# Two transformer layers on one core: copies and splits on ScalarE, six single PSUM banks, heads one by one, expert weights behind the first keys

**Profiler page.** One profiled execution on the slowest core, in us unless ns is written; L12 is line 12 of the kernel. 1 busy time (PEld: TensorE's weight loads), 2 busy tenths in 40 slices (PEclk: granted clock), 3 DMA queues, 4 the chain that ended last, 5 costly groups with the idle time before them and its releaser, 6 DMA issues. The chain is left out here.

```text
span 808.4 us, 12077 instructions
## 1 busy us (share of the span) xinstructions
PE 668.4 (83%) x4472; PEld 334.0 (41%) x4472; DVE 537.4 (66%) x1127; ACT 270.1 (33%) x373; POOL 284.5 (35%) x283
## 2 busy tenths in 40 slices
PE   2238759748798699998899998968889979998996
PEld 2112212221134344434444464644555546665553
DVE  2539846854557577687664389759768767868554
ACT  0210138203353034452355513422532521522221
POOL 3532003101121243315444464145554422444453
PEclk9855559955698799999999999989999998999999
DMA  5486010500005220003231000653381171021120
GB/s 110 130 189 143 1 45 2 79 5 1 1 0 96 75 57 1 1 8 80 86 63 54 27 27 13 123 120 90 95 163 34 46 158 42 28 57 40 54 64 14
DMA packets 33167, 48.89 MB, mean 60 GB/s; under 512 B 5456, under 2 KB 20824, under 8 KB 31512
## 3 DMA queue, kind: packets, MB, share of 16 engines
q1 hardware_dynamic: 33108, 48.11, 25.9%
HBM read 40.13 MB, written 7.87 MB: 59 GB/s over the span
## 5 line engine op out<-in xcount | busy, mean ns | idle before, releaser
L753 POOL TENSOR_TENSOR hid_w<-hid,cw_all 128x512 f32<-128x512 f32 x128 | 167.5, 1310 | 210.4 <-DVE hid L1039 148.3
L917 DVE TENSOR_REDUCE M<-mb 128x2 f32<-128x768 f32 (+1 forms) x112 | 121.9, 1089 | 68.3 <-PE mb L1129 66.7
L1250 PE MATMUL y_ps<-hid_w,w_dn 128*128 128x512 f32 x272 | 148.7, 631 | 20.0 <-POOL hid_w L753 19.2
L798 ACT ACTIVATE probs<-eb 128x1024 f32<-128x1024 f32 (+1 forms) x112 | 102.8, 918 | 138.0 <-PE eb L1157 137.9
L1082 PE MATMUL gu<-h_hi,w_hi 128*128 128x512 f32 x248 | 141.9, 572 | 6.8 <-DVE hid L1039 3.6
L824 ACT ACTIVATE silu<-gu 128x512 f32<-128x512 f32 x120 | 71.6, 597 | 220.2 <-PE gu L1084 185.4
L1030 DVE SCALAR_TENSOR_TENSOR silu<-silu,gu 128x512 f32<-128x512 f32 x120 | 82.0, 684 | 69.2 <-ACT silu L824 68.2
L732 POOL TENSOR_SCALAR_AFFINE_SELECT probs<-probs 128x512 f32<-128x512 f32 x64 | 41.4, 646 | 185.4 <-ACT probs L798 185.4
L1039 DVE TENSOR_TENSOR hid<-silu,gu 128x512 f32<-128x512 f32 x120 | 81.8, 682 | 34.9 <-PE gu L1084 26.4
L1084 PE MATMUL gu<-h_hi,w_lo 128*128 128x512 f32 x248 | 99.8, 403 | 0.0
L1083 PE MATMUL gu<-h_lo,w_hi 128*128 128x512 f32 x248 | 99.8, 402 | 0.0
(11 more groups left out here) (145 smaller groups left out, 774.3 us busy)
## 6 DMA issues: line engine op xcount, KB each, us to landing
cw_all<-cw_dram SPq DMA_DIRECT2D x64, 256.0 KB, 3.5
w_raw<-wexp SPq DMA_DIRECT2D x17, 256.0 KB, 4.4
qs<-q_dram SPq DMA_DIRECT2D x32, 128.0 KB
q_dram<-q_parts SPq DMA_DIRECT2D x16, 192.0 KB, 2.8
k_dram<-k_parts SPq DMA_DIRECT2D x16, 192.0 KB, 3.3
ks<-k_dram SPq DMA_DIRECT2D x16, 192.0 KB
w_dn<-wexp SPq DMA_DIRECT2D x17, 128.0 KB, 2.8
qs<-q_dram SPq DMA_DIRECT2D x32, 64.0 KB
```

The source lines that it names most:

```text
L753: pool.tensor_tensor(hid_w[:, unit(j, n) % HOLD, :], hid[:, n % 2, :], cw_all[:, i % RING, :], ALU.mult).then_inc(f_hw, 1)
L798: act.activation(prob[:, i % 2, 2 * two:2 * two + 2, lo:hi], pair_of("scores", n, j)[:, :, lo:hi], ACT.Exp, scale=SCALE).then_inc(taking(" ...
L917: dve.reduce_max(M[:, t, pair, :], pair_of("max", n, j)[:, :, lo:hi], AX.X).then_inc(taking("max", n, j), 1)
L1250: pe.matmul(y_ps[:], w_dn[:, e, D * c:D * c + D], hid_w[:, unit(j, n) % HOLD, :], start=n == 0, stop=n == UNITS[l] - 1).then_inc(f_dn, 1)
```

**Timings so far.**

| quantity | value |
|---|---|
| median of 3 runs | 803.95 us (803.37 to 804.56) |
| the profiled execution's own time | 810.16 us |
| its span | 808.4 us |
| TensorE matmuls busy | 668.4 us, 83% |
| VectorE busy | 537.4 us, 66% |
| ScalarE busy | 270.1 us, 33% |
| GpSimd busy | 284.5 us, 35% |
| mean granted TensorE clock | 0.885 |

**Computes.**

```python
for layer in (0, 1):
    h = layernorm(x) * (1 + ca) + sa
    x = x + ga * attention(h)      # 16 heads of 8; layer 0: keys within 256 of the query
                                   # layer 1: windows of 64 with stride 32, first 512 rows kept
    h = layernorm(x) * (1 + cb) + sb
    x = x + gb * experts(h)        # 8 experts of hidden size 256, top 2 of the router,
                                   # softmax over the two; layer 0 has a shared expert besides
# an expert: (silu(h @ w1) * (h @ w3)) @ w2
# ga, gb: sign kept, size at least 0.25
```

**Patch.**

- From VectorE to ScalarE go the normalised rows (xh, r_xh, now scale and shift of an activation, with two small additional GpSimd steps), the copies oT, mT, cwT and h_hi, and two of the four steps of each split; q and k become steps of their own.
- The gate products leave VectorE: GpSimd multiplies the gate into the output weights (fold), and ScalarE applies the other gate while it copies y out of PSUM, by a transposed gate made in the setup.
- The eight small picks of the router become two operations.
- PSUM is six single banks, and the scheduler gives a free one to any step that fills PSUM; max and scores work on one head (layer 0) or one half (layer 1) at a time, and may run up to three ahead of their takers. out_T works on one tile at a time.
- The load of the first expert weights comes behind the load of the first keys.
- The cost and priority tables of the scheduler are changed, and with them the order of the steps; the scheduler counts the bytes of transfers too.

```diff
-N_MAX = [T * PAIRS, T]
-N_EXP = [GROUPS * T, T]
-N_SCORE = [2 * N_EXP[0], N_EXP[1]]
+N_MAX = [T * HEADS, 2 * T]
+N_PV = [GROUPS * T, T]
+N_SCORE = [4 * N_PV[0], 2 * N_PV[1]]
+BANKS = 6
+LEAD = 3
 
...
-SOONER = dict(start=[-70, -1, 17, -5, -1, 0, -1, -1],
-              max=[-10, 3, 0, 0, 1, 0, 0, 92],
-              exp=[32, 46, 0, 0, 0, -19, 1, 0],
...
+SOONER = dict(start=[41, 9, 39, -215, -248, -111, -147, -32],
+              max=[5, 20, 150, 41, -69, -57, -59, -36],
+              exp=[23, 137, -78, -1, -37, -45, -44, -84],
...
-            add(("w_load", k, j), weights("w_load", k - 1), weights("w_lo", k - 2),
+            add(("w_load", k, j), weights("w_load", k - 1) or ("k_load", 0, 0), weights("w_lo", k - 2),
...
-        buffer = buffer_of(*s)
-        if buffer is not None:
-            holder[buffer] = s
-        for buffer, held in list(holder.items()):
-            if s[1:] == held[1:] and s[0] == TAKERS[held[0]][-1]:
-                del holder[buffer]
-                emptied[buffer] = t + cost[s] + 0.1
+        if s[0] in TAKERS:
+
+            k = max((k for k in banks if banks[k] <= t), key=lambda k: (banks[k], k))
+            del banks[k]
+            holds[s] = bank[s] = k
+        for name, takers in TAKERS.items():
...
-        mb = ps("mb", [P, 2, SEQ])
-        eb = ps("eb", [P, 2, SEQ])
+
+
+        room = [ps(f"room{k}", [P, SEQ]) for k in range(BANKS)]
         side = ps("side", [P, SEQ])
-        gu = ps("gu", [P, 2, SEQ])
...
-                    pool.wait_ge(s_var, j + 1)
+                    pool.tensor_scalar(shift_a[:, 0, :], mv_a[:, :, 0], -1.0, None, ALU.mult).then_inc(s_var, 1)
+                    pool.wait_ge(s_var, upto(j, TWO, 1))
+                    if j:
+                        pool.wait_ge(s_xh, upto(j, FOUR, 0))
                     pool.tensor_tensor(rstd_a[:], var_a[:], minus_half[:], ALU.pow).then_inc(s_rstd, 1)
+                    pool.wait_ge(s_var, upto(j, TWO, 2))
+                    pool.wait_ge(s_rstd, j + 1)
+                    pool.tensor_tensor(shift_a[:, 1, :], shift_a[:, 0, :], rstd_a[:], ALU.mult).then_inc(s_shift, 1)
                 elif name == "bias":
...
+                elif name == "fold":
+                    if j == 0:
+                        pool.wait_ge(s_w, N_W)
+                        pool.wait_ge(s_gl, 16)
+                    else:
+                        wait_filled(pool, "project", 0, j - 1)
+                    pool.tensor_tensor(wo_gated[:], wo_sb[l][:], gate[:, b, l, :], ALU.mult).then_inc(s_fold, 1)
...
-                if name == "hT":
+                if name == "xh":
+                    act.wait_ge(s_shift, j + 1)
+                    if j:
+                        wait_filled(act, "xT", 0, j - 1)
+                    for t in range(T):
+                        act.activation(xh_a[:, t, :], X[:, b, t, :], ACT.Identity, bias=shift_a[:, 1, t:t + 1],
+                                       scale=rstd_a[:, t:t + 1]).then_inc(s_xh, 1)
...
+                elif name in ("q_hi", "k_hi"):
+                    w = name[0]
+                    parts, at, bias, stored = (q_parts, 2, bq_sb, s_qw) if w == "q" else (k_parts, 0, bk_sb, s_kw)
                     if j == 0:
                         act.wait_ge(s_w0, N_W0)
                     else:
-                        act.wait_ge(s_qsp, upto(j, FOUR, 0))
-                        act.wait_ge(s_ksp, upto(j, FOUR, 0))
-                    wait_filled(act, "qk", 0, j)
-                    act.activation(qf[:], mb[:, 0, :], ACT.Identity, bias=bq_sb[l][:]).then_inc(s_qf, 1)
-                    act.activation(kf[:], mb[:, 1, :], ACT.Identity, bias=bk_sb[l][:]).then_inc(free["mb"], 1)
+                        act.wait_ge(stored, upto(j, DMA2, 0))
+                    wait_filled(act, w, 0, j)
+                    act.activation(parts[:, at, :], home(w, 0, j)[:], ACT.Identity, bias=bias[l][:]).then_inc(s_hi[w], 1)
...
+                elif name in ("q_mid", "k_mid"):
+                    w = name[0]
+                    wait_taken(act, w, 0, j)
+                    act.activation((q_parts if w == "q" else k_parts)[:, 1, :], (qf if w == "q" else kf)[:],
+                                   ACT.Copy).then_inc(s_mid[w], 1)
+                elif name == "mT":
+                    wait_filled(act, "max_T", 0, j)
+                    if j:
+                        act.wait_ge(s_mw, upto(j, DMA1, 0))
+                    act.activation(mT[:], home("max_T", 0, j)[:].bitcast(BF16)[0:MROWS, 0:SEQ],
+                                   ACT.Copy).then_inc(taking("max_T", 0, j), 1)
+                elif name == "oT":
+                    i = n // T if l == 0 else n
+                    act.wait_ge(s_pv, upto(j, N_PV, n + 1))
+                    if i == 0 and j:
+                        wait_filled(act, "out_T", T - 1, j - 1)
+                    if l == 0:
+                        act.activation(oT[:, i, :], side[:], ACT.Copy).then_inc(s_oT, 1)
+                    else:
+                        act.activation(oT[:, :, P * n:P * n + P],
+                                       side[:].rearrange("p (g s) -> p g s", g=GROUPS), ACT.Copy).then_inc(s_oT, 1)
...
+                elif name == "cwT":
+                    wait_filled(act, "cw_T", 0, j)
+                    if j:
+                        act.wait_ge(f_cwd, upto(j, DMA1, 0))
+                    act.activation(cwT[:], home("cw_T", 0, j)[0:E, :], ACT.Copy).then_inc(taking("cw_T", 0, j), 1)
+                elif name == "h_hi":
+                    wait_taken(act, "r_xT", 0, j)
+                    if j:
+                        wait_filled(act, "u", UNITS[JOBS[j - 1][0]] - 1, j - 1)
+                    act.activation(h_hi[:], hT_f[:], ACT.Copy).then_inc(f_hhi, 1)
                 elif name == "exp":
...
-                        two = n % 2
-                        act.activation(prob[:, i % 2, 2 * two:2 * two + 2, lo:hi],
-                                       pair_of("scores", n, j)[:, :, lo:hi], ACT.Exp,
+                        act.activation(prob[:, i % 2, n % 4, lo:hi], into[:, lo:hi], ACT.Exp,
                                        scale=SCALE).then_inc(taking("scores", n, j), 1)
                     else:
                         for w_ in range(2):
...
                     if j:
-                        act.wait_ge(f_xe, j)
-                    act.activation(yT[:], y_ps[:], ACT.Identity).then_inc(f_yT, 1)
+                        wait_filled(act, "y_T", 0, j - 1)
+                    else:
+                        act.wait_ge(s_gateT, 4)
+                    act.activation(yT[:], y_ps[:], ACT.Copy, scale=gateT[:, l * B + b:l * B + b + 1]).then_inc(f_yT, 1)
...
-                elif name == "split":
-
-                    if j:
-                        dve.wait_ge(s_qw, upto(j, DMA2, 0))
-                        dve.wait_ge(s_kw, upto(j, DMA2, 0))
-                    dve.wait_ge(s_qf, j + 1)
-                    dve.tensor_copy(q_parts[:, 2, :], qf[:]).then_inc(s_qsp, 1)
-                    wait_taken(dve, "qk", 0, j)
-                    dve.tensor_copy(k_parts[:, 0, :], kf[:]).then_inc(s_ksp, 1)
-                    dve.wait_ge(s_qsp, upto(j, FOUR, 1))
-                    dve.tensor_tensor(qf[:], qf[:], q_parts[:, 2, :], ALU.subtract).then_inc(s_qsp, 1)
-                    dve.wait_ge(s_ksp, upto(j, FOUR, 1))
-                    dve.tensor_tensor(kf[:], kf[:], k_parts[:, 0, :], ALU.subtract).then_inc(s_ksp, 1)
-                    dve.wait_ge(s_qsp, upto(j, FOUR, 2))
-                    dve.tensor_copy(q_parts[:, 1, :], qf[:]).then_inc(s_qsp, 1)
-                    dve.wait_ge(s_ksp, upto(j, FOUR, 2))
-                    dve.tensor_copy(k_parts[:, 1, :], kf[:]).then_inc(s_ksp, 1)
-                    dve.wait_ge(s_qsp, upto(j, FOUR, 3))
-                    dve.tensor_tensor(q_parts[:, 0, :], qf[:], q_parts[:, 1, :], ALU.subtract).then_inc(s_qsp, 1)
-                    dve.wait_ge(s_ksp, upto(j, FOUR, 3))
-                    dve.tensor_tensor(k_parts[:, 2, :], kf[:], k_parts[:, 1, :], ALU.subtract).then_inc(s_ksp, 1)
+                elif name in ("q_rest", "k_rest"):
+
+                    w = name[0]
+                    rest, first, bias = (qf, q_parts[:, 2, :], bq_sb) if w == "q" else (kf, k_parts[:, 0, :], bk_sb)
+                    if j == 0:
+                        dve.wait_ge(s_w0, N_W0)
+                    dve.wait_ge(s_hi[w], j + 1)
+                    dve.scalar_tensor_tensor(out=rest[:], in0=home(w, 0, j)[:], scalar=bias[l][:], in1=first,
+                                             op0=ALU.add, op1=ALU.subtract).then_inc(taking(w, 0, j), 1)
+                elif name in ("q_low", "k_low"):
+                    w = name[0]
+                    rest, parts, at = (qf, q_parts, 0) if w == "q" else (kf, k_parts, 2)
+                    dve.wait_ge(s_mid[w], j + 1)
+                    dve.tensor_tensor(parts[:, at, :], rest[:], parts[:, 1, :], ALU.subtract).then_inc(s_low[w], 1)
...
                 elif name == "take":
```

(175 more changed lines are left out.)

432 lines of the change are left out of this document (199 added, 233 removed).

**After the run.** Change in run time: +2.0%.

The changed kernel takes 819.54 us (median of 4 runs, 817.53 to 831.99) beside 803.66 us for the kernel before: 1.0198 times as long, 95% interval 1.0155 to 1.024. It is slower, by 1.6 to 2.4%. The execution that was profiled was the longest, 831.99 us at a mean granted clock of 0.849, where the others took 817.53 to 821.46 us at 0.868 to 0.873, so its time at half clock stands above theirs, and its busy times probably do too.

What follows compares the result with a forecast made beforehand. The prediction took TensorE to bound the kernel, busy 668 us of an 808 us span. Its terms, for maxima, first keys, half clock and expert-stage order, summed as 804 - 15 - 7 - 15 - 5 = 762 us, range 728 to 798.

Steps and rivals of the forecast that it cites:

- Waits for the maxima: TensorE waits 27.3 us for maxima VectorE has yet to take; six single banks let scores run ahead, saving 15 us.
- The wait for the first keys' load: TensorE waits 8.2 us for the first keys at the start; queuing weights behind them saves 7 us.
- The half clock: TensorE in 60:100 and 160:200, granted clock 0.50: some 59 us busy, 29 lost; denser early work wins half, 15 us.
- From 300 us TensorE was said to be filled: From 300 us TensorE is busy 50.00 of 50 us at full clock, so the change can give little there.
- Waits for the weighted hidden rows: TensorE waits 19.2 us for weighted hidden rows; better order in the expert stage saves some 5 us.
- VectorE's lighter load: 128 more maxima at about 147 ns fixed add 19 us; about 100 us of copies, splits and gate products leave VectorE.
- The way to the slower side: Copies moved to ScalarE queue behind twice as many exponentials, delaying each batch's chain: about 820 us; slower overall given 0.11.
- the three terms for waits: TensorE's savings on waits: 15 us for maxima, 7 us for the first keys' load, 5 us for weighted hidden rows.

**Why the prediction was wrong.**

The forecast was 762 us (728 to 798), faster at 0.85; the kernel took 819.54 us beside 803.66, ratio 1.0198.

The step that failed is a term that the sum did not have. The sum (804 less 15, 7, 15 and 5 us) took the 668 us of TensorE's own work as unchanged by the change, and only its waits and its clock as free to move. Taking the heads of layer 0 one by one separated products that ran two at a time. Score products use 48 or 51 rows of the array, one head of a pair from row 0 on and the other from row 64 on. As neighbours two of them start together: in the maximum pass (384 columns, half clock) a pair and its two mask products, which use all 128 rows, cost 0.86 us, and 1.30 us when a mask product stands behind each head. In the profiled executions matmul time rose by 117.8 us (668.4 to 786.2), more than the 95.9 us of idle time that vanished; counted from start to start, 58.5 us of the rise are score products of the maximum pass, 26.6 us the second scores and 13.3 us the mask products.

This is the main cause, shown from both sides: in the kernel before, with nothing changed but the mask product put between the two heads of the maximum pass, the time rose by 9.4% (878.96 us beside 807.88); in the changed kernel, with the pairs put side by side again in both passes, it came to 764.43 us beside 807.88 (0.9507), with 662.3 us of matmuls, and with the pairs of the maximum pass alone to 783.4 us (0.9734).

The Trainium skill, page "TensorEngine Tiling (Array Packing)", section "Key Properties", says that tiles of the array operate independently and that a change of the tiling mode drains the engine. The traces agree with the first by the two products that start together. Of the second they show only that no two heads overlap across a mask product: it begins 0.43 us after a head of 384 columns, and the next head 0.22 us behind that.

Point by point:

- Waits for the maxima, 27.3 us, of which 15 were to go: they fell to 1.3 us, but because TensorE had become the slower of the two. With the pairs restored they are 13.8 us, so 13.5 us went, close to the 15.
- The wait for the first keys' load, of which 7 us were to go: it changed little (8.2 to 6.7 us), but the maximum pass began at 48.63 us and not at 60.43 (at 51.0 us with the pairs restored). The gain at the start was real and was used up in the maximum pass.
- The half clock, 15 us to be won by denser work: it went the other way. With 2 x (1 - mean granted clock) x span as the time at half clock, 186 us in the profiled execution before became 251 us in the profiled one after and 208 to 216 us in its others, though TensorE was busy 58.18 of 60 us in 100:160. The forecast took such time as half lost; two executions of the kernel before, with 185 and 121 us at half clock, had spans of 806.2 and 806.7 us, which does not bear that out. With the pairs restored it was 126 to 144 us. The Trainium skill, page "TensorE: Matmul & The Clock Gate", section "What's actually happening", puts the higher clock down to how busy the engine has been. Here TensorE's matmul row was full, 20.00 of 20.00 us in 120:140, at 0.50, so that row alone does not foretell the clock.
- From 300 us TensorE was said to be filled, so that little could be won there: that held for 300:350, the stretch that was read, but 44.9 of the 140.0 us of idle time lay behind 350 us. With the pairs restored 30.5 us lay there.
- Waits for the weighted hidden rows, 5 of 19.2 us to go: they fell to 2.8 us, and to 4.4 us with the pairs restored; the term was too small.
- VectorE's lighter load, 19 us more for single maxima and about 100 us less for what leaves it: right. The single maxima take 688 and 554 ns, which gives 152 ns fixed (an estimate by the slope between 384 and 512 elements) for the 147 taken, and VectorE went from 537.4 to 466.1 us.
- The way to the slower side, copies that queue on ScalarE behind the exponentials: not what happened. ScalarE was busy 360.1 us, and TensorE waited 1.1 us for its exponentials in layer 0 and 0.4 us in layer 1. The 820 us named for this way came out by another cause, which is chance.

So the terms added up to about the right number for a kernel that keeps its pairs: 762 us forecast, 764.43 us measured for it. Its gain was made up otherwise: idle time fell by 42.8 us where the three terms for waits came to 27, and matmul time by only 6.1 us where a higher clock was to give 15. The closeness is largely luck.

How much of the 117.8 us is lost overlap at an unchanged clock and how much is the longer stretch at half clock was not separated: moving the mask products alone, in an unchanged order of steps, went with 186 and then 255 us at half clock in the profiled executions, but what made the clock stay low is open. The windowed products of layer 1, whose steps now keep to one half of the rows, went from 14.6 to 27.7 us busy; to mix the halves again there was not tried.

**What to carry to other kernels.**

Before a step is cut into smaller ones, look in the profile at count times mean beside busy time of its matmuls: where busy is about half, two products run at once (here on separate rows), and a product over all rows that comes to stand between them takes that away. An engine that binds has to be costed in its own busy time, not only in its waits; when its waits vanish and its busy time grows with the same count of instructions, the work itself has become dearer, and shorter waits are no proof of a gain.

**What was not expected of the hardware.**

TensorE was busy for all of three stretches in a row of the changed kernel, and its granted clock stayed at half:

```profile
120.00:140.00 20.00, 20.00 (x76) 3.90 (x75) 9.60 (x15) 8.03 (x16) 2.46 (x4) 0.50 0.00 0
140.00:160.00 20.00, 20.00 (x68) 3.96 (x67) 10.40 (x16) 7.15 (x14) 2.00 (x4) 0.50 0.00 1
160.00:180.00 20.00, 20.00 (x77) 4.01 (x76) 8.41 (x15) 8.04 (x16) 2.55 (x4) 0.50 0.00 1
```

The clock stayed low like this also in the kernel before when each mask product was put behind its own head: there TensorE was busy 19.99 of 20.00 us in 80:100, at 0.50. Why is open.

Products of different passes pair as well when they happen to be neighbours on different rows: here one of the second scores (L1187) and one of the maximum pass (L1165) of the changed kernel, by their place in the order a first and a second head of a pair, start at 141.21 us together.

```profile
141.21 0.60 PE L1187 MATMUL room<-qs,ks 51*128 51x512 bf16 x1
141.21 0.60 PE L1165 MATMUL room<-ks,qs 48*128 48x512 bf16 x1
```

Two neighbours that are both first heads, and so on the same rows, do not start together; the second starts 0.29 us later:

```profile
144.33 0.50 PE L1187 MATMUL room<-qs,ks 51*128 51x384 bf16 x1
...
144.62 0.63 PE L1165 MATMUL room<-ks,qs 48*128 48x512 bf16 x1
```
